# A routing stage written out turn by turn, with its deviations on ScalarE instead of GpSimd

**Profile.** The page is one execution under the profiler, slowest core; times in us unless marked ns, Lnnn a source line. Parts: engine busy times, 40 slices in busy tenths (PEclk is TensorE's granted clock), DMA queues, the critical chain, the costliest instruction groups (busy, mean ns, idle before and its releaser), DMA issues.

```text
span 1896.9 us, 66681 instructions
## 1 busy us (share of the span) xinstructions
PE 1590.3 (84%) x28008; PEld 1164.6 (61%) x28009; DVE 1471.7 (78%) x3879; ACT 934.6 (49%) x1938; POOL 795.7 (42%) x816
## 2 busy tenths in 40 slices
PE   5777464289935999999999999999999999999863
PEld 4344254279934776666776676666677667766542
DVE  3787654459866888888888888888888988888864
ACT  2777455356622445444444444444444444444373
POOL 0576757769953113323322421522421432332345
PEclk9888755589976999999999999999999999999886
DMA  7610010122230000000000000000000000000337
GB/s 201 166 56 1 1 40 32 43 64 61 64 121 2 3 3 8 8 3 9 8 3 7 10 3 3 14 3 3 13 3 3 8 9 3 8 8 3 104 91 233
DMA packets 87462, 67.65 MB, mean 36 GB/s; under 512 B 22400, under 2 KB 79232, under 8 KB 86432
## 3 DMA queue, kind: packets, MB, share of 16 engines
q1 hardware_dynamic: 64576, 38.59, 7.4%
q0 software_dynamic: 7680, 17.38, 2.8%
q10 hardware_dynamic: 14944, 7.82, 1.5%
HBM read 39.55 MB, written 29.45 MB: 36 GB/s over the span
## 4 chain that ended last, share of the span: by engine, by line
PE 49%; DVE 12%; ACT 4%; issue 2%; DVEq 0%; DMA 0%; POOL 0%; another core or an unknown queue 0%; POOLq 0%; ACTq 0%
PE psum L1964 8%; PE psum L1889 8%; PE psum L1858 4%; PE psum L1867 4%; PE psum L1927 2%; PE psum L1933 2%; PE psum L1935 2%; PE psum L1881 2%; PE psum L1846 2%; PE psum L1937 2%; PE psum L1936 2%; PE psum L1947 2%; PE psum L1874 2%; PE psum L1928 2%; ACT at_vT L1703 1%
## 5 line engine op out<-in xcount | busy, mean ns | idle before, releaser
L1758 POOL TENSOR_TENSOR at_xres<-at_xn,attn_rows 128x512 f32<-128x512 f32 x32 | 40.9, 1278 | 404.0 <-DVE at_xn L388 404.0
L1889 PE MATMUL psum<-attn_w,at_qa 128*128 128x128 f32 x1536 | 199.3, 284 | 0.0
L1964 PE MATMUL psum<-at_vT,attn_w 128*128 128x512 f32 x384 | 180.6, 614 | 6.8 <-ACT at_vT L1703 5.8
L1889 PEld LDWEIGHTS psum<-attn_w,at_qa 128*128 128x128 f32 x1536 | 181.3, 194 | 6.0 <-issue 0.7
L1549 DVE TENSOR_SCALAR at_kb<-at_kf,const 128x512 f32<-128x512 f32 x192 | 177.2, 983 | 0.0
L1763 POOL TENSOR_TENSOR at_xn<-at_sqk,attn_rows 128x512 f32<-128x512 f32 x48 | 63.5, 1324 | 200.9 <-DVE at_sqk L388 200.8
L1555 DVE STREAM_TRANSPOSE at_vb<-at_vT 32x512 uint32<-32x512 uint32 x192 | 134.7, 701 | 1.9
L1675 ACT ACTIVATE at_qa<-at_qf,const 128x512 f32<-128x512 f32 x192 | 127.5, 712 | 1.6
L1719 ACT ACTIVATE at_qa<-psum,attn_bf 128x512 f32<-128x512 f32 x192 | 122.0, 678 | 10.3 <-PE psum L1964 5.2
L1571 DVE TENSOR_TENSOR at_weights<-psum,const 128x1024 f32<-128x1024 f32 x96 | 115.6, 1204 | 11.0 <-PE psum L1858 11.0
L1858 PE MATMUL psum<-at_qa,at_kb 64*64 64x64 f32 x6144 | 113.3, 223 | 9.5 <-issue 5.3
(11 more groups left out here) (322 smaller groups left out, 4052.8 us busy)
## 6 DMA issues: line engine op xcount, KB each, us to landing
ex_xs<-sorted_x SPq DMA_DIRECT2D x80, 65.0 KB
ti_rows<-tile_rows SPq DMA_DIRECT2D x8, 640.0 KB
x<-in_L_attn_x ACTq DMA_DIRECT2D x8, 512.0 KB, 8.8
tile_rows<-in_L_attn_x SPq DMA_DIRECT2D x8, 512.0 KB
ex_feats<-token_y SPq DMA_DIRECT2D x4, 1024.0 KB, 8.0
tile_y<-ti_rows SPq DMA_DIRECT2D x16, 192.0 KB
out<-x ACTq DMA_DIRECT2D x12, 256.0 KB
expert_w<-in_L_ffn_w SPq DMA_DIRECT2D x1, 2048.0 KB, 9.1
```

Source lines behind the costliest of these rows:

```text
L1889: last = mm(bank(f.s, 1)[:, c * D:(c + 1) * D], hidden[f.s][:, t, c * P:(c + 1) * P], k.w2[:, f.l, t, :], start=(t == 0 and c == 0), stop= ...
L1964: mm(bank(f.s, c), k.w1[:, f.l, c * P:(c + 1) * P], hT[f.s][:], start=True, stop=True).then_inc(hid_ready, 1)
```

**Starting point.**

- median of 3 runs: 1884.55 us (1883.78 to 1885.35)
- profiled execution's own time: 1899.86 us
- its span in the trace: 1896.9 us
- mean granted TensorE clock: 0.906
- busy: PE, DVE, ACT, POOL: 84%, 78%, 49%, 42%
- first scatter of the routing stage starts: 261.8 us
- last scatter of the routing stage starts: 382.5 us

**Task.**

```python
h = _layernorm(x, axis=-1) * (1 + cb) + sb
x = x + gb * _L0_ffn_ref(h, ...)

def _L0_ffn_ref(x, centroids, w1, b1, w2, b2, gamma, beta):
    ...
    feats = x.reshape(-1, d)
    aff = feats @ centroids.T
    eid = jnp.argmax(aff, axis=1)
    mu = jnp.mean(feats, axis=-1, keepdims=True)
    var = jnp.var(feats, axis=-1, keepdims=True)
    xhat = (feats - mu) * jax.lax.rsqrt(var + EPS)
    out = jnp.zeros_like(feats)
    for e in range(E):
        mask = (eid == e).astype(feats.dtype)[:, None]
        h = xhat * gamma[e] + beta[e]
        y = feats + jax.nn.relu(h @ w1[e] + b1[e]) @ w2[e] + b2[e]
        alpha = jax.nn.sigmoid(feats @ centroids[e])[:, None]
        out = out + mask * (alpha * y + (1.0 - alpha) * feats)
    return out.reshape(B, S, d)
```

**Change tried.** The loop of two batches per pass is replaced by turns written out. Turn b issues batch b's scatters, does batch b+1's modulation, affinities and choices, normalises batch b+2 and takes statistics of b+3. The deviations, GpSimd's `(var + eps) ^ -0.5`, become `exp(-0.5 * ln(var + eps))` on ScalarE; the shifts (minus mean times inverse deviation) go to VectorE, with `mv`, `rstd` and `shift` double-buffered. VectorE writes the positions straight into the tile that the scatters use, so GpSimd's copy of them and its drain go. GpSimd only waits and issues. SyncE no longer forwards the end of the scatters; the writers wait for the scatter's semaphore themselves.

```diff
@@ VectorE
-                def route(b, i):
+                def input_shift(b):
+                    dve.wait_ge(rstd_ready, b + 1)
+                    nc.vector.scalar_tensor_tensor(shift[b % 2][:], mv[b % 2][:, :, 0], -1.0, rstd[b % 2][:], ALU.mult, ALU.mult).then_inc(shift_ready, 1)
+
+                def feature_statistics(b):
+                    dve.wait_ge(feats_ready, b * 2 + 2)
+                    statistics(nc, lambda c: feats[:, b * CPB + c, :], fstats, fmv, CPB).then_inc(fstats_ready, 1)
+
+                def feature_shift(b):
+                    dve.wait_ge(frstd_ready, b + 1)
+                    nc.vector.scalar_tensor_tensor(fshift[:], fmv[:, :, 0], -1.0, frstd[:], ALU.mult, ALU.mult).then_inc(fshift_ready, 1)
+
+                def gates(b):
+                    dve.wait_ge(ea_ready, b + 1)
+                    if b >= 2:
+                        dve.wait_ge(*reused(b))
...
+                def choices(b):
                     dve.wait_ge(back_ready, b * 2 + 2)
...
+                def places(b):
                     st.mark(nc.vector.tensor_copy(runs[:, :, 0], runs[:, :, CPB]))
                     dve.wait_ge(counts_ready, b + 1)
...
-                    nc.vector.tensor_copy(found[i][:], posf[:]).then_inc(pos_ready, 1)
+                    if b >= 2:
+                        dve.wait_ge(*reused(b))
+                    nc.vector.tensor_copy(pos[b % 2][:], posf[:]).then_inc(pos_ready, 1)
...
-                for b, after, then, i in batches(dve):
-                    if then is not None:
-                        dve.wait_ge(rstd_ready, b + 2)
-                        input_statistics(then)
-                    route(b, i)
+                for b in TURNS:
+                    if real(b + 2):
+                        input_shift(b + 2)
+                    if real(b + 3):
+                        input_statistics(b + 3)
+                    if real(b):
+                        feature_shift(b)
+                        gates(b)
+                    if real(b + 1):
+                        choices(b + 1)
+                        feature_statistics(b + 1)
+                        places(b + 1)
@@ GpSimd
-                def deviations(v, r, sh, seen, ready, b):
-                    pool.wait_ge(seen, b + 1)
-                    st.mark(nc.gpsimd.tensor_tensor(sh[:], v[:, :, 0], cst(k, "minus_one"), ALU.mult))
-                    st.done(inverse_deviation(nc, st, k, r, v, CPB))
-                    nc.gpsimd.tensor_tensor(sh[:], sh[:], r[:], ALU.mult).then_inc(ready, 1)
...
-                for b, after, then, i in batches(pool):
-                    st.begin(b, first)
-                    if then is not None:
-                        pool.wait_ge(xn_ready, b * 2 + 4)
-                        deviations(mv, rstd, shift, stats_ready, rstd_ready, then)
-
+                for b in range(NB):
                     pool.wait_ge(number_ready, b + 1)
+                    pool.wait_ge(pos_ready, b + 1)
                     pool.wait_ge(rows_ready, b + 1)
-                    pool.wait_ge(pos_ready, b + 1)
-                    nc.gpsimd.tensor_tensor(pos[i][:], found[i][:], nothing[:], ALU.add)
-                    pool.drain()
                     for c in range(CPB):
-                        if c == SPLIT and after is not None:
-                            deviations(fmv, frstd, fshift, fstats_ready, frstd_ready, after)
-                        nc.gpsimd.indirect_dma_start(sorted_x, bass.IndirectOffsetOnAxis(ap=pos[i][:, c:c + 1], axis=0),
-                                                     rows[i][:, c, :], None).then_inc(scattered[i], 16)
+                        nc.gpsimd.indirect_dma_start(sorted_x, bass.IndirectOffsetOnAxis(ap=pos[b % 2][:, c:c + 1], axis=0),
+                                                     rows[b % 2][:, c, :], None).then_inc(scattered[b % 2], 16)
@@ ScalarE
+                def input_deviation(b):
+                    act.wait_ge(stats_ready, b + 1)
+                    inverse_deviation_by_log(nc, st, k, rstd[b % 2], mv[b % 2]).then_inc(rstd_ready, 1)
...
-                for b, after, then, i in batches(act):
-                    if after is not None:
-                        modulated(after)
...
+                for b in TURNS:
+                    if real(b + 2):
+                        input_deviation(b + 2)
+                    if real(b + 1):
+                        modulated(b + 1)
+                    if real(b):
+                        feature_deviation(b)
+                        feature_rows(b)
+                    if real(b + 1):
+                        features(b + 1)
+                        gate_exponential(b + 1)
+                    if real(b + 2):
+                        normalised(b + 2)
@@ TensorE
-                transposed(0)
-                affinities(0)
-                for b, after, then, i in batches(pe):
-                    if after is not None:
-                        transposed(after)
...
+                for b in TURNS:
+                    if real(b + 1):
+                        affinities(b + 1)
+                        counts(b + 1)
+                    if real(b + 2):
+                        transposed(b + 2)
@@ SyncE
-                with sp.Fori(0, NB // 2 - 1) as it:
-                    for i in two:
-                        sp.wait_ge(scattered[i], it * (16 * CPB) + 16 * CPB)
-                        sp.sem_inc(rows_free, 1)
```

More of the change, by code:

```diff
@@ L797, in experts @@
         xn, fT = each("xn", [P, GC, D]), each("fT", [P, G])
-        stats, mv, rstd, shift = (m.sb(f"ex_{n}", [P, CPB] + w) for n, w in (("stats", [6]), ("mv", [2]), ("rstd", []), ("shift", [])))
+        stats = m.sb("ex_stats", [P, CPB, 6])
+        mv, rstd, shift = (each(n, [P, CPB] + w) for n, w in (("mv", [2]), ("rstd", []), ("shift", [])))
         fstats, fmv, frstd, fshift = (m.sb(f"ex_{n}", [P, CPB] + w) for n, w in (("fstats", [6]), ("fmv", [2]), ("frstd", []), ("fshift", [])))
@@ L804, in experts @@
         amax, alpha, vmax = (m.sb(f"ex_{n}", [P, CPB]) for n in ("amax", "alpha", "vmax"))
-        posf, found, nothing = m.sb("ex_posf", [P, CPB]), each("found", [P, CPB], dt=U32), m.sb("ex_nothing", [P, CPB], U32)
+        posf = m.sb("ex_posf", [P, CPB])
         runs = m.sb("ex_runs", [P, E, CPB + 1])
@@ L837, in experts @@
             s_(n) for n in ("w1_ready", "tT_ready", "tT_taken", "h_ready", "hid_scalar", "hid_vector", "y_sum", "y_ready"))
-        (scaled, f_added) = (s_(n) for n in ("scaled", "f_added"))
+        (scaled, f_added, shift_ready, fshift_ready) = (s_(n) for n in ("scaled", "f_added", "shift_ready", "fshift_ready"))
         scattered = [s_(f"scattered{i}") for i in two]
         xs_loaded, y_stored = k.rows_by_queue, k.rows_by_pool
-        rows_free, y_room = s_("rows_free"), s_("y_room")
+        y_room = s_("y_room")
         returned = [s_(f"returned{q}") for q in range(QUARTERS)]
-        vec_route, vec_tiles, pool_route, pool_steps = s_("vector_route"), s_("vector_tiles"), s_("pool_route"), s_("pool_steps")
+        vec_route, vec_tiles, act_route, pool_steps = s_("vector_route"), s_("vector_tiles"), s_("scalar_route"), s_("pool_steps")
         bank = lambda s, i: k.ps[4 * s + i]
@@ L847, in experts @@
         x_at = lambda c: k.x[:, bass.ds(c, 1), :].squeeze(1)
-        LAST = NB - 1
+        real = lambda b: 0 <= b < NB
+        reused = lambda b: (scattered[b % 2], 16 * CPB * (b // 2))
         class Experts:
@@ L858, in load @@
                 return [self.eng.snap(r, min_val=0, max_val=E - 1) for r in self.regs]
[L860 to L869, removed]
+        TURNS = range(-2, NB)
         with nc.Block() as block:
@@ L873, in _ @@
             def _(dve):
-                st = Steps(dve, vec_route, ROUTE_STEPS)
+                st = Steps(dve, vec_route, 0)
+                each_expert = lambda t: t[:].unsqueeze(2).to_broadcast([P, CPB, E])
                 def input_statistics(b):
-                    statistics(nc, lambda c: x_at(b * CPB + c), stats, mv, CPB).then_inc(stats_ready, 1)
-                def route(b, i):
-                    st.begin(b)
+                    statistics(nc, lambda c: x_at(b * CPB + c), stats, mv[b % 2], CPB).then_inc(stats_ready, 1)
+                def input_shift(b):
[11 more added lines that the diff above has]
+                        dve.wait_ge(*reused(b))
+                    st.done(nc.vector.tensor_scalar(alpha[:], alpha[:], 1.0, None, ALU.add))
+                    nc.vector.reciprocal(rows[b % 2][:, :, ALPHA], alpha[:])
+                    nc.vector.tensor_copy(rows[b % 2][:, :, NUMBER], cst(k, "number")[:, b * CPB:(b + 1) * CPB]).then_inc(number_ready, 1)
+                def choices(b):
                     dve.wait_ge(back_ready, b * 2 + 2)
@@ L887, in route @@
                     dve.wait_ge(amax_ready, b + 1)
-                    each_expert = lambda t: t[:].unsqueeze(2).to_broadcast([P, CPB, E])
```

(84 more changed lines are left out.)

**Forecast.** GpSimd paced routing at 16.4 us a turn; freed, a cross-engine turn of about 12.0 us would bound it. Savings of 22 + 12 - 3 = 31 us, taken as 29, gave 1855.5 us, between 1848 and 1863 us.

**Effect.** The edit saved 1.7% of the run time.

| | before | after |
|---|---|---|
| median | 1884.49 us (1883.78 to 1885.35, 4 runs) | 1852.97 us (1850.40 to 1856.23, 4 runs) |
| ratio | | 0.9833, 95% interval 0.9816 to 0.9851 |
| first scatter of the routing stage starts | 261.84 us | 263.31 us |
| last scatter starts | 382.48 us | 349.81 us |
| from one batch's first scatter to the next one's | 16.3 to 16.5 us, the last two 15.0 and 14.9 us | 10.3 to 11.7 us |

The change saves 31.5 us, 1.7%. Between the two profiled executions the last scatter comes 32.7 us earlier, of which 0.9 us arose before the code that changed.

A forecast was written before the change was run, and what follows sets the result against it.

The forecast's parts named there:

- the chain across engines: Routing stage: each turn still crosses engines after the change; laid out over one turn this gives about 12.0 us.
- GpSimd's 10.1 us: Routing stage: GpSimd's floor per turn, eight scatters with their gaps, once 6.2 us of other work is removed.
- 12.0 forecast: Routing stage: one turn after the change takes about 12.0 us, down from 16.4 us.
- a path through all engines: Routing turn: chunks, transposes, modulation, affinities (5.3 us), then VectorE's choices, statistics, places (6 us), delaying next feature shift and rows.
- The busy times: Routing turn: ScalarE goes from 9.6 to 10.6 us busy, VectorE from 8.4 to 9 us.
- no engine alone sets the turn: Routing stage: no engine's busy time alone forbids a turn of 10.6 us.
- The last two turns: End of routing: without input statistics or normalisation they go at the scatters' 10.2 us, saving 6.2 us each minus some drain.
- The start: Start of routing: first scatter comes 3 us later, since the first shift waits behind VectorE's memset.
- The sum: Whole routing stage: 22 + 12 - 3 = 31 us saved, taken as 29 us.
- five turns: Routing stage: five turns save 4.4 us each, 22 us in the sum.
- The rival: Routing stage: engines wait in a ring of about 19.7 us, costing 8 x 3.3 us, giving 1911 us; chance of slower 0.03.

**Why the prediction was right, and where its steps missed.**

The forecast was 1855.5 us, from 1848 to 1863; the change measured 1852.97 us, against 1884.49 us before.

**The cause.** Before, GpSimd set the pace of the routing stage: in each turn of 16.4 us it issued eight scatters at 1.26 us and did two inverse deviations between them, each with a power of 1.66 us, and a copy of the positions, while the other engines waited (ScalarE 5.4 us a turn for the feature shift). The change takes that arithmetic off GpSimd and orders the turns so that the other engines keep up: turns fell to 11.2 us on average and the last scatter, for which the experts wait, starts at 349.8 instead of 382.5 us. That is where the 31.5 us of the medians come from.

**Neither part gains it alone.** With the loop merely written out, the ratio was 0.9996 (0.9986 to 1.0007). With the deviations moved to ScalarE, the shifts to VectorE and the order and the single buffers kept, the kernel took 1870.14 us, 14.4 us less than before, at turns of 13.65 us. With the new order and direct positions, but the deviations on GpSimd, it took 1880.90 us, 3.7 us less (ratio 0.9986, 0.9974 to 0.9999, hardly clear of noise), at turns of 16.11 us. 14.4 and 3.7 make 18 us; the other 13 come only with both. (The first of these kernels still copied the positions on GpSimd and drained, 1.7 us from the rows' end to the first scatter; what part of the 13 us that is, beyond the last batch's, was not tried by itself.) The forecast was right that GpSimd had to be freed first, and right to add up the chain across engines and not to stop at GpSimd's 10.1 us.

**The turn: 12.0 forecast, 11.2 measured.** The forecast named a path through all engines: normalised chunks, transposes, modulation, affinities, then VectorE's choices, feature statistics and places, whose end delays the next feature shift and so the rows. The path is there: in every turn that still had input statistics the rows waited 0.7 to 1.2 us for that shift. From one normalisation through it to the next but one (286.13 to 308.88 us) it takes 22.75 us in two turns, 11.4 us a turn. What the forecast did not name is a second, shorter ring of nearly the same weight: ScalarE's normalisation (3.2 us), transposes (1.2), modulation (0.8), TensorE's affinities (5.3, as the forecast had read), maximum (0.6) and again the normalisation, which in ScalarE's order stands behind the features and the exponential: 11.2 us in one turn. With the products by the centroids issued twice, 3.4 us more in a turn, most turns became 14.6 us and the last scatter came 25.6 us later, as this ring says; the longer one would by an estimate have come to 13.1 us, (22.75 + 3.4) / 2. So both rings stand in the changed kernel, at 11.2 and 11.4 us a turn. With ScalarE's normalisation moved ahead of the features, VectorE's feature statistics began 3.1 us later, the first four turns took 13.8 to 14.0 us and the kernel 1862.51 us. So the path was right, a second one beside it was missed, and the turn was put 0.8 us too long; the forecast gives only the total of its layout, so it stays open which part of it was too long.

**The busy times.** The forecast put ScalarE at 9.6 us a turn before and 10.6 us after, VectorE at 8.4 and 9 us. It had scaled a stretch of 18 us that is no whole turn. The turn from 311.02 to 327.39 us before the change has (PE, PEld, DVE, ACT, POOL):

```profile
311.02:327.39 16.37, 8.26 (x36) 7.27 (x36) 7.97 (x50) 8.92 (x22) 12.55 (x17) 0.50 0.10 33
```

So ScalarE went from 8.9 to 9.6 us, and VectorE from 8.0 to between 7.4 and 8.2 us. The conclusion that no engine alone sets the turn held.

**The last two turns.** The forecast gave them the scatters' 10.2 us and a saving of 6.2 us each, as if they had taken 16.4 us before. Before the change they took 15.0 and 14.9 us, since there GpSimd had no input deviation left to compute; the first scatters of the last three batches, before:

```profile
343.74 1.05 POOL L1037 DMA_INDIRECT sorted_x<-ex_rows,ex_pos  x1 [1.46 <-issue]
...
358.70 0.98 POOL L1037 DMA_INDIRECT sorted_x<-ex_rows,ex_pos  x1 [1.45 <-issue]
...
373.57 0.98 POOL L1037 DMA_INDIRECT sorted_x<-ex_rows,ex_pos  x1 [1.45 <-issue]
```

And after the change only the last had 10.3 us; the one before took 11.2 us, since in ScalarE's order the last batch's modulation, which waits for its normalisation and transposes, still stood ahead of the rows. The two saved 8.3 us together, not 12.

**The start.** The first scatter was to come 3 us later and came 1.5 us later (263.31 for 261.84 us). The first shift does wait behind VectorE's memset: ScalarE was idle 3.2 us for it. But the first statistics were done 0.9 us earlier in this execution (at 236.8 for 237.7 us), before the code that changed, so that counted from them the delay is 2.4 us and the forecast's term was nearly right.

**The sum.** 31 us were added up (22 for five turns, 12 for the last two, 3 lost at the start) and 29 taken. In the two traces the terms are 25.9, 8.3 and -1.5 us, together the 32.7 us by which the last scatter came earlier; the medians differ by 31.5 us. That the total came so close is in part luck: the five turns saved 3.9 us more than forecast and the last two 4 us less.

**The rival.** 1911 us, for engines that wait for one another in one ring of 19.7 us, did not come: a chain of that kind was there and 22.75 us long, but it starts with a batch's normalisation and comes back to that of the next batch but one, so that each turn pays half of it. It was no idle fear, though: one exchange in ScalarE's order gave back 9.5 us.

**What to carry to other kernels.**

Where an engine that issues every transfer of a stage (here GpSimd with its scatters) also does arithmetic, price its own minimum per turn first, but then lay out every ring that crosses engines, in the written order of each, and divide it by the turns that it spans: the new pace is the longest ring per turn, not the busiest engine, which here was busy 9.6 us of 11.2. A stage's last turns have less to do, before and after, and need a price of their own. Two changes can be worth more together than apart (here 31.5 us against 18), when each alone only hands the limit to what the other would have removed. Before exchanging two steps on an engine, ask who waits for the one that moves back.

**What the runs showed of the hardware.**

A power on GpSimd took 1.66 us for 128x8 values, against 0.20 us for a product or sum of the same shape; logarithm and exponential on ScalarE together took 0.5 us. The Trainium skill, "ScalarE: Activation LUTs", section "What ACT_TABLE_LOAD costs", gives an ACTIVATE with a pointer operand as 280 ns plus 0.833 ns an element; by that page an estimate for 8 elements is 287 ns, and the trace's logarithm took 289 to 296 ns.

A scatter kept GpSimd busy for 0.96 us and cost 1.26 us with the gap, while the median time to its landing was 2.3 us. The Trainium skill, "Perfetto Trace Analysis", section "DMA Instruction — SWDGE (GPSIMD)", says that the profile's window of such a DMA ends when the last descriptors are generated and not when the data has moved; the trace agrees.

Four products with the 8 columns of the centroids, which the trace records as eight matmuls, kept TensorE for 1.7 to 1.9 us at a granted clock of 0.50 (1.2 GHz), and their eight weight loads were busy for 1.8 us, while four transposes of the same tile with 128 columns took 1.09 us: few columns did not make a product cheap. The granted clock stayed at 0.50 in this stretch before and after the change, so the ring's 5.3 us of affinities are at that level. What they would take at 2.4 GHz was not tried.
